# Selective scan on one core: another order of the DMA issues, and the products dt*x at another place in GpSimd's program

## The edit

In the loop over steps the sync engine issues the same DMAs with the same waits in another order. `store_rows` goes from the fifth to the third place, ahead of `load_dx(6s+3)`, which now comes before `load_dt(6s+4)`. `load_dx(6s+4)` goes ahead of `load_dt(6s+5)`, `load_b(s+1, 0)` ahead of `load_dt(6s+6)`, `load_dx(6s+6)` ahead of `load_dt(6s+7)`, and `load_dx(6s+7)` ahead of `load_c(s+1, 0)` and `load_dt(6s+8)`. In GpSimd's program `times_x` of the two halves comes one turn earlier (in turns 6 and 7, not 7 and 8), and in turn 6 it stands ahead of `make_u(9)`. No instruction is added or removed.

```diff
--- before.py
+++ after.py
@@ -507,19 +507,19 @@
                 for s in range(NSTEP):
                     load_c(s, 1)
                     load_dx(6 * s + 5)
+                    store_rows(s + 1)
+                    load_dx(6 * s + 3)
                     load_dt(6 * s + 4)
-                    load_dx(6 * s + 3)
-                    store_rows(s + 1)
+                    load_dx(6 * s + 4)
                     load_dt(6 * s + 5)
-                    load_dx(6 * s + 4)
+                    load_b(s + 1, 0)
                     load_dt(6 * s + 6)
-                    load_b(s + 1, 0)
                     load_dx(6 * s + 8)
+                    load_dx(6 * s + 6)
                     load_dt(6 * s + 7)
-                    load_dx(6 * s + 6)
+                    load_dx(6 * s + 7)
                     load_c(s + 1, 0)
                     load_dt(6 * s + 8)
-                    load_dx(6 * s + 7)
                     load_b(s + 1, 1)
                     load_dt(6 * s + 9)
 
@@ -765,10 +765,10 @@
                     s, p, h, r = pair_of_step(P)
                     if P:
                         times_c(P - 1)
+                    if p in (6, 7) and s + 1 < NSTEP:
+                        times_x(s + 1, p - 6)
                     if r in (0, 5):
                         make_u(P + 3)
-                    if p in (7, 8) and s + 1 < NSTEP:
-                        times_x(s + 1, p - 7)
                 times_c(LAST - 1)
         for s in (*dt_loaded, *dx_loaded, *b_loaded, *c_loaded):
             nc.gpsimd.sem_clear(s)
```

## What the kernel has to compute

```python
# x: (B, D=192, L=4096); K=4 directions; N=16 states per channel
delta = softplus(dts + dt_bias)
def step(h, inp):
    u_t, d_t, B_t, C_t = inp
    h = exp(d_t[..., None] * A) * h + (d_t * u_t)[..., None] * B_t[:, :, None, :]
    y = einsum('bkdn,bkn->bkd', h, C_t)
    return (h, y)
_, ys = lax.scan(step, h0, (xs, delta, Bs, Cs))
```

## Baseline

| | |
|---|---|
| median of 3 runs | 32391.9 us (32361.2 to 32406.12) |
| profiled execution | 32355.67 us, span 32353.9 us |
| VectorE (DVE) busy | 24363.5 us, 75% |
| GpSimd (POOL) busy | 20770.9 us, 64% |
| TensorE (PE) busy | 22059.0 us, 68% |
| ScalarE (ACT) busy | 14451.6 us, 45% |
| L721 scans on VectorE | 6144 of 2317 ns, 13945.3 us busy |
| L704 `make_u` on VectorE | 2048 of 2291 ns, 4691.7 us busy, idle before 1968.3 us |
| L758 `times_c` on GpSimd | 3072 of 4524 ns |
| L750 `make_u` on GpSimd | 1024 of 4526 ns, 4634.7 us busy |
| L738 `times_x` on GpSimd | 512 of 2615 ns, 1338.4 us busy |
| L471 `load_dx`, issue to landing | min 6.1, median 8.3, max 13.1 us |

### Its profile

The page is one execution under the profiler, slowest core; times in us unless marked ns, Lnnn a source line. Parts: engine busy times, 40 slices in busy tenths (PEclk is TensorE's granted clock), DMA queues, the critical chain, the costliest instruction groups (busy, mean ns, idle before and its releaser), DMA issues. The chain is left out here.

```text
span 32353.9 us, 157017 instructions
## 1 busy us (share of the span) xinstructions
PE 22059.0 (68%) x40992; PEld 5780.3 (18%) x40992; DVE 24363.5 (75%) x12744; ACT 14451.6 (45%) x17385; POOL 20770.9 (64%) x5013
## 2 busy tenths in 40 slices
PE   7777477774777747777477774777747777477774
PEld 1121111211112111121111211112111121111211
DVE  8858688586885868858688586785868858688586
ACT  5545255452554525545255452454525545255452
POOL 6839368393683936839368393683936839368393
PEclk8878688786887868878688786887868878688786
DMA  4515345153451534515345153451534515345153
GB/s 111 117 44 132 74 111 117 44 131 73 111 117 45 131 74 110 117 44 131 73 112 117 44 132 73 111 118 44 132 73 111 117 45 131 75 109 117 44 131 73
DMA packets 1063990, 3083.35 MB, mean 95 GB/s; under 512 B 326904, under 2 KB 345496, under 8 KB 1053872
## 3 DMA queue, kind: packets, MB, share of 16 engines
q1 hardware_dynamic: 1063088, 3073.31, 42.3%
HBM read 1280.32 MB, written 165.22 MB: 45 GB/s over the span
## 5 line engine op out<-in xcount | busy, mean ns | idle before, releaser
L721 DVE TENSOR_TENSOR_SCAN arena<-ps,arena 128x1024 f32<-128x1024 f32 x6144 | 13945.3, 2317 | 980.6 <-ACT ps L649 980.5
L758 POOL TENSOR_TENSOR arena<-arena 128x2048 f32<-128x2048 f32 x3072 | 13851.5, 4524 | 1083.6 <-ACT arena L658 1066.5
L563 PE MATMUL ps<-arena,scan_consts 128*32 128x512 f32 x24576 | 12011.4, 660 | 3326.0 <-POOL arena L758 3324.5
L649 ACT ACTIVATE ps<-arena 128x1024 f32<-128x1024 f32 x6144 | 6814.0, 1110 | 6780.2 <-DVE arena L721 6775.3
L704 DVE TENSOR_TENSOR arena<-ps,arena 128x2048 f32<-128x2048 f32 x2048 | 4691.7, 2291 | 1968.3 <-ACT ps L634 1964.4
L563 PEld LDWEIGHTS ps<-arena,scan_consts 128*32 128x32 f32 x24576 | 2652.8, 120 | 12993.2 <-issue 8113.9
L750 POOL TENSOR_TENSOR arena<-arena 128x2048 f32<-128x2048 f32 x1024 | 4634.7, 4526 | 313.7 <-DMA arena<-arena 257.9
L547 PE MATMUL ps<-xs,arena 96*128 96x512 f32 (+1 forms) x4096 | 2983.4, 883 | 924.9 <-DVE arena L704 892.6
L738 POOL TENSOR_TENSOR arena<-arena,xs 96x1024 f32<-96x1024 f32 x512 | 1338.4, 2615 | 2192.0 <-ACT arena L619 2192.0
L1026 POOL TENSOR_TENSOR arena<-arena 96x1024 f32<-96x1024 f32 x192 | 446.1, 2343 | 3447.3 <-DVE arena L1132 3447.3
L634 ACT ACTIVATE ps<-arena 128x1024 f32<-128x1024 f32 x2048 | 2075.8, 1014 | 1179.9 <-DMA arena<-arena 1179.4
(11 more groups left out here) (121 smaller groups left out, 14352.4 us busy)
## 6 DMA issues: line engine op xcount, KB each, us to landing
arena<-arena SPq DMA_DIRECT2D x3072, 512.0 KB, 7.3
arena<-rows_scratch SPq DMA_DIRECT2D x2048, 512.0 KB, 7.2
rows_scratch<-arena SPq DMA_DIRECT2D x256, 128.0 KB, 8.0
gate_scratch<-arena SPq DMA_DIRECT2D x64, 384.0 KB, 3.4
arena<-gate_scratch SPq DMA_DIRECT2D x64, 384.0 KB, 5.6
xs<-x_in SPq DMA_DIRECT2D x8, 3072.0 KB, 23.8
out<-arena SPq DMA_DIRECT2D x64, 384.0 KB, 3.0
fold_scratch<-arena SPq DMA_DIRECT2D x8, 2916.0 KB, 16.6
```

Source lines behind the costliest of these rows:

```text
L563: mm = pe.matmul(ps[32 * q:32 * q + 32, YBANK + half, :], state_sum, ring[:, P % RING, u, half * T:(half + 1) * T], start=False, stop=r == ...
L649: act.activation(decay_bank(U), dt_rep[:, dt_slot[g], :], ACT.Exp, scale=neg_a[:, col:col + 1])\
L721: v.tensor_tensor_scan(state, flip(decay_bank(U), k), state, 0.0 if first else carry[:, p, u:u + 1], ALU.mult, ALU.add).then_inc(S.h_made, 1)
L758: pool.tensor_tensor(ring[:, P % RING], ring[:, P % RING], c_rep[:, 2 * n:2 * n + 2, :], ALU.mult)\
```

## A guess before measuring

The prediction took GpSimd to become the bound, busy 77.4 us of an 82.4 us step. Of its 4.2 us waits about 1 us stays, so 3.3 us x 256 = 850 us (2.6%) less: 31,540 us, range 31,310 to 31,980.

## On the chip

The edit saved 1.5% of the run time.

The changed kernel takes 31881.74 us (median; 31863.53 to 31900.07), against 32376.55 us for the kernel before on the same chip: a ratio of 0.985, with an interval of 0.9833 to 0.9867, or 495 us less. That is 1.5% where 2.6% had been forecast: inside the predicted range, near its slow end, and well short of the 850 us of the sum.

The account below looks back on a forecast made before the run.

Parts of the forecast that it names:

- the 850 us of the sum: Forecast gain in the scan: 3.3 us of GpSimd's waits a step x 256 = 850 us, 2.6%.
- which wait goes: At the copy of the next step's second dx: issuing its load about 9 us earlier removes ScalarE's 4.80 us wait.
- the gain is to be read from GpSimd's waits: In the scan's loop between VectorE and GpSimd: at most GpSimd's waits of 4.2 us a step go.
- about 1 us stays: Of GpSimd's 4.2 us a step, about 1 us remains, as VectorE's scans hang on the store of y.
- the fourth and fifth that the prediction named: VectorE's fourth and fifth scan pairs, said to hang on the store of y, which waits for GpSimd's twelfth product.
- GpSimd becomes the bound: In the scan VectorE runs up to 6 us ahead, leaving GpSimd, busy 77.4 us a step, as the bound.
- this needs the product dt*x sooner: In GpSimd's program: the earlier dx load needs dt*x directly after the sixth product by C, done some 9 us earlier.
- The way to a slower time: The 2.9 us slip of u and products reaches VectorE, or row store delays a dx load: 32,650 us, chance 0.05.

## Looking back

### Why the prediction named the right load and forecast too large a gain

**The main cause.** In the sync engine's queue the load of the next step's second dx stood behind the load of C, and that one waits until GpSimd has finished the ninth product by C of the step. The ninth product is the first of the three in the first line here; the second line has the waits of the loads of C for GpSimd's products in the whole trace before (us, times, longest).

```profile
1106.12 13.48 POOL L758 TENSOR_TENSOR arena<-arena 128x2048 f32<-128x2048 f32 x3
...
SPq L478 <- POOL arena L758: 3326.5, 480, 10.1
```

So a dx whose slot was free at 1103.5 us was issued at 1112.90 us, and VectorE stood still 4.8 us for it. Over all steps of that trace this load was issued 7.2 us after its slot was free on average (3.0 to 9.4 us), and ScalarE waited 3.4 us a step for it. It held back TensorE as well, whose projection of the next slice begins only when VectorE has made its u: TensorE's wait there fell from 892.6 to 349.5 us with the change, and the sum behind the projection, which began 2.9 us after GpSimd's twelfth product had ended, now began 0.8 us after it. With that single load put ahead of the C load in the kernel before, and nothing else changed, the time was 31883.44 us, the same as the 31881.74 us of the whole change. With that one load put back, and everything else of the change kept, it was 32335.86 us, the same as before (ratio 0.9998). In these two runs and in the trace, a load that was ready did not pass one that waited in the same queue. The Trainium skill states in "DMA: Bandwidth & Descriptors", section "Anatomy of one DMA — SWDGE (gpsimd) path", in a note on DMAs in general, that a semaphore wait takes place on the issuing sequencer before it dispatches the DMA. The trace agrees: the load of C was issued at 1110.66 us, when the ninth product had ended, and the dx behind it only then.

**Right: which wait goes.** The prediction named this load and its delay of about 9 us; it was 9.4 us at the place that it had read, 7.2 us on average. For ScalarE's wait for dx loads it had one sum, 4.6 us a step: 3.4 us of them stood at this load and 1.2 us at the step's first dx, which it had going some 3 us earlier. Over the trace the wait fell from 1179.4 to 151.7 us.

**Right: that the gain is to be read from GpSimd's waits.** The prediction took not the wait that is removed but the wait of GpSimd before its products by C, 4.2 us a step, as what can be won at most. All the kernels bear this out. Each time is taken against the kernel before that ran beside it (32376.55 us for the whole change, 32342.12 us for the one load put back and for the store alone, 32398.88 us for the others):

| kernel | GpSimd's wait before its products by C, us (against 1083.6) | time against before, us |
|---|---|---|
| products dt*x earlier, old DMA order | 1104.6 (+21) | -19 |
| the change, with the one load put back | 1058.7 (-25) | -6 |
| the whole change | 582.6 (-501) | -495 |
| only the one load exchanged | 577.2 (-506) | -515 |
| new DMA order, products in their old place | 564.5 (-519) | -521 |
| only the store of y later | 420.6 (-663) | -651 |
| the change, and the store of y later | 0.0 (-1084) | -1118 |

The time goes with this wait to within 40 us in every line.

**Wrong: the term "about 1 us stays".** The prediction took GpSimd's waits of 4.2 us a step, left about 1 us of them for the store of y, which ties VectorE to GpSimd's twelfth product, and came to 3.3 us a step (4.2 less 1 is 3.2). What stayed was 582.6 us / 256 = 2.3 us. So 1.9 to 2.0 us a step was won. The store had been the larger of the two causes all along: in the kernel before, with the late load left as it was and only the store of y moved later in ScalarE's program, the time was 31691.37 us, 651 us less. Of the 1,028 us that ScalarE no longer waited for dx it waited 558 us more for the sum of y, and VectorE, which no longer waited 1,032 us before its u, waited 538 us more before its scans. The loop is seen in the timeline after, in a step in column order (its slice of the image is read and written column by column): GpSimd's twelfth product, TensorE's projection and then its sum of that product, ScalarE's store, and VectorE's next scan.

```profile
1022.77 7.11 PE L547 MATMUL ps<-xs,arena 96*128 96x512 f32 x8
1023.60 4.57 POOL L758 TENSOR_TENSOR arena<-arena 128x2048 f32<-128x2048 f32 x1
...
1029.81 4.58 PE L563 MATMUL ps<-arena,scan_consts 128*32 128x512 f32 x8
...
1034.43 1.91 ACT L664 ACTIVATE ys<-ps 96x1024 f32<-96x1024 f32 x1 [4.02 <-PE ps L563]
...
1037.35 2.35 DVE L721 TENSOR_TENSOR_SCAN arena<-ps,arena 128x1024 f32<-128x1024 f32 x1 [3.67 <-ACT ps L649]
```

And in a step in row order, up to GpSimd's fifth product of the new step:

```profile
1260.15 4.50 POOL L758 TENSOR_TENSOR arena<-arena 128x2048 f32<-128x2048 f32 x1
...
1264.70 3.62 PE L563 MATMUL ps<-arena,scan_consts 128*32 128x512 f32 x8 [1.71 <-POOL arena L758]
...
1268.36 1.02 ACT L664 ACTIVATE ys<-ps 96x1024 f32<-96x1024 f32 x1 [4.93 <-PE ps L563]
...
1270.52 2.35 DVE L721 TENSOR_TENSOR_SCAN arena<-ps,arena 128x1024 f32<-128x1024 f32 x1 [3.81 <-ACT ps L649]
...
1287.56 4.53 POOL L758 TENSOR_TENSOR arena<-arena 128x2048 f32<-128x2048 f32 x1 [0.51 <-ACT arena L658]
```

VectorE's wait stands at the second scan of the third pair, one pair ahead of the fourth and fifth that the prediction named. From the start of the twelfth product to the start of the fifth of the next step, GpSimd has six instructions of about 4.5 us, 27.0 us of work. In the step in row order the way round takes 27.4 us (1260.15 to 1287.56), in the one in column order 30.9 us (1023.60 to 1054.47). The difference of 3.5 us is there in three pieces: the sum starts 1.7 us after the product has ended (1028.10), where in the other step it starts 0.1 us after it, because TensorE is still at the projection; the sum takes 4.58 us, not 3.62; and the store takes 1.91 us, not 1.02. These two steps lie far apart. Over all steps of the trace the way round took 29.7 us on average in column order and 28.9 us in row order, against the same 27.0 us of work; the sum took 4.4 us in both, and only the store's 0.9 us is there in every step in column order. The prediction gave no working for its 1 us, and none of these pieces is in it. With the store moved out of VectorE's way the waits of GpSimd fell to 0.0 us and the time to 31281.24 us, which shows that this loop held back the rest.

**Wrong: "GpSimd becomes the bound".** After the change it still waited 582.6 us. It became the bound only with the store of y moved as well. The Trainium skill advises, in "Perfetto Trace Analysis", section "Identifying the Most-Contended Engine", to find the bottleneck by occupancy, the share of the time in which an engine is busy, and to work on that engine first. Taken over the whole span, other layers included, that names VectorE (76% against GpSimd's 65% after the change). Taken within the scan it names GpSimd, with 77.4 us of a step of 82.4 us against VectorE's 72.8 us, and there the trace agrees: the floor that the change and the later store reached together is GpSimd's. The 1,118 us that they won came out of waits, without less work for VectorE or GpSimd.

**Wrong: "this needs the product dt*x sooner".** The prediction held that the earlier load needs its product dt*x, which GpSimd makes, earlier too. The new DMA order with the products in their old place took 31878.33 us, as fast as the whole change, and the new place of the products with the old order 32379.99 us, as slow as the kernel before. In the old place the first half's product is ready at 1098.9 us, 4.7 us ahead of the slot that its load waits for (1103.5).

**The way to a slower time did not come about.** The prediction feared that the work that GpSimd now does later, or the row store at its new place, might reach VectorE. The u and the product by C behind the moved product slipped by 2.9 us, but the u ended at 1075.29 us and VectorE's scan of that pair began at 1079.96 us, 4.7 us later. The row store ahead of a dx load made no load late: ScalarE waited 0.02 us a step for that dx, before and after.

### What to carry to other kernels

In a queue that issues in program order, look for what each transfer stands behind, and not only for what it waits: one load that was ready 7.2 us before it was issued, on average over the steps, cost 495 us in all, and one exchange of two lines gave it back. Before a removed wait is credited in full, look for the next gate in the same loop: here more than half of what was taken away (1,028 us) came back at the store of y (558 us), so the gain is the fall in the waits of the busiest engine of that stage, not the wait that goes. When two gates hang on the same engine, removing either gives its own part (495 and 651 us) and both together nearly the sum (1,118 us), down to that engine's own work.

### What the runs showed of the hardware

The row store (128 KB) took the sync engine's queue longer to issue right behind two loads. The duration of its issue, as min/median/max in ns, before and after:

```profile
L449 SPq DMA_DIRECT2D rows_scratch<-arena x256: 335/3710/3789, 202.8 to 31678.1; - x128
...
L449 SPq DMA_DIRECT2D rows_scratch<-arena x256: 302/308/591, 204.8 to 31215.8; - x128
```

Before, it mostly came 0.7 us after a dx load that itself followed a dt load by 0.6 us: 3.71 us to issue and 8.0 us to landing at the median. At its new place, mostly 2 to 6 us after the last issue, it took 0.31 us and 3.0 us. One load close ahead did not do the same: in the kernel after with the store of y later, the row store mostly came 0.7 us after a single dx load, and took 0.46 us to issue and 6.3 us to landing at the median. It was worth nothing here: in the kernel with only the one load exchanged the store still took 8.0 us to land, and the time was the same.

Reading and writing the slice in column order costs more on three engines: TensorE's projection took 7.11 us, against 3.70 us for the same eight matmuls in row order, ScalarE's store of y 1.91 us against 1.02 us, and GpSimd's product dt*x 2.85 us against 2.35 us. The granted clock explains little of the projection: it was 0.90 there, a mean of the levels of 2.4 and 1.2 GHz, and 1.00, all at 2.4 GHz, in row order, and 3.70 us at 0.90 would be 4.1 us. In the kernel before, a projection in column order took 7.12 us at a granted clock of 0.57, as long as the one at 0.90. In the sum behind it the clock does explain the time: the windows of the sum in column order (first) and in row order, with the granted clock as the third number from the end.

```profile
1029.80:1034.40 4.60, 4.59 (x9) 0.98 (x8) 3.88 (x2) 0.61 (x1) 4.60 (x2) 0.78 0.67 230
...
1264.60:1268.30 3.70, 3.60 (x8) 0.80 (x8) 2.11 (x1) 0.00 (x0) 3.70 (x2) 1.00 0.39 157
```

In column order the 0.78 says that a part of the stretch ran at 1.2 GHz, and in row order the 1.00 that all of it ran at 2.4 GHz. 3.62 us at 1.00 would be 4.6 us at 0.78, and 4.58 us was measured. Longer sums are no mark of column order, since their mean was 4.4 us in both kinds of step. Why the clock fell there, where TensorE had been busy with the projection for 7.1 us without a gap, stays open.
